# Second attention: its scores in five PSUM banks taken in turn, and the out-projection in the bank of the head sums

### Which function is being tuned?

```
x = x + L0_attn(ln(x)) + L0_moe(ln(x))           # x is (16, 256, 128): 32 tiles of 128 tokens
xn = ln(x)
qkv = xn @ W_qkv + b_qkv                         # 16 heads of 8
q, k = ln_per_head(q), ln_per_head(k)
scores = q @ k.T / sqrt(8)
scores[(col > row) | (row - col >= 64)] = -inf   # causal, window of 64
out = softmax(scores) @ v
x = x + (out @ W_out + b_out) + L1_ffn(xn)
```

### What was edited?

The eight score banks that a cycle needs (four of queries, four of keys) are taken in turn from five: 0, 1, 2, 3 and 6. Use n goes to bank n modulo 5 of that list, and TensorE waits for the reader of use n-5, where before it waited for the reader of use n-4. The out-projection's result moves from bank 6 to the free columns of bank 7. The instructions, their shapes and their order on each engine stay; only banks and waits differ.

```diff
-        outp, sumsT, denT = PA[:, 6, 0:D], PA[:, 7, 0:P], PA[:, 7, P:2 * P]
+        outp, sumsT, denT = PA[:, 7, 2 * P:2 * P + D], PA[:, 7, 0:P], PA[:, 7, P:2 * P]
+        SCORES = (0, 1, 2, 3, 6)
+        def query_use(x, g):
+            return (8 * x - 4 if x else 0) + g
+        def key_use(x, g):
+            return 8 * x + 8 + g
+        def query_bank(x, g):
+            return SCORES[query_use(x, g) % 5]
+        def key_bank(x, g):
+            return SCORES[key_use(x, g) % 5]
...
+            last_query, last_key = {}, {}
+            for x in range(NT):
+                for g in range(4):
+                    last_query[query_use(x, g)] = 4 * x + g + 1
+                    last_key[key_use(x, g)] = 4 * x + g + 1
+            def bank_free(use):
+                use -= 5
+                while use >= 0 and use not in last_query and use not in last_key:
+                    use -= 5
+                if use in last_query:
+                    pe.wait_ge(max_done, last_query[use])
+                elif use in last_key:
+                    pe.wait_ge(exp_done, last_key[use])
...
             def query_scores(x):
...
                 for g in range(4):
-                    wait(pe, exp_done, 4 * (x - 2) + g + 1)
-                    if x == 1:
-                        pe.wait_ge(max_done, g + 1)
-                    nc.tensor.matmul(PA[:, g].rearrange("p (r k) -> p r k", r=R), identb[:],
+                    bank_free(query_use(x, g))
+                    nc.tensor.matmul(PA[:, query_bank(x, g)].rearrange("p (r k) -> p r k", r=R), identb[:],
...
             def key_scores(x):
...
                 for g in range(4):
-                    wait(pe, max_done, 4 * min(x + 1, NT - 1) + g + 1)
-                    nc.tensor.matmul(PA[:, g].rearrange("p (r q) -> p r q", r=R), identb[:],
+                    bank_free(key_use(x, g))
+                    nc.tensor.matmul(PA[:, key_bank(x, g)].rearrange("p (r q) -> p r q", r=R), identb[:],
```

More of the change, by code:

```diff
@@ L1154, in query_scores @@
                             at = slice(32 * g, 32 * g + 32)
-                            last = nc.tensor.matmul(PA[q0:q0 + QW, g, r * P:(r + 1) * P], QT[x % 4][at, r, q0:q0 + QW],
+                            last = nc.tensor.matmul(PA[q0:q0 + QW, query_bank(x, g), r * P:(r + 1) * P], QT[x % 4][at, r, q0:q0 + QW],
                                                     KT[b % 3][at, w0:w0 + P], start=False, stop=(r == R - 1), skip_group_check=True)
@@ L1168, in key_scores @@
                     at = slice(32 * g, 32 * g + 32)
-                    nc.tensor.matmul(PA[:, g], const.onesb[at, :], MT[x % 2][at].rearrange("p r q -> p (r q)"),
+                    nc.tensor.matmul(PA[:, key_bank(x, g)], const.onesb[at, :], MT[x % 2][at].rearrange("p r q -> p (r q)"),
                                      start=False, stop=False, skip_group_check=True)
@@ L1174, in key_scores @@
                         at = slice(32 * g, 32 * g + 32)
-                        last = nc.tensor.matmul(PA[:, g].rearrange("p (r q) -> p r q", r=R)[:, :, q0:q0 + QW],
+                        last = nc.tensor.matmul(PA[:, key_bank(x, g)].rearrange("p (r q) -> p r q", r=R)[:, :, q0:q0 + QW],
                                                 KT[b % 3][at, w0:w0 + P], QT[x % 4][at, :, q0:q0 + QW],
@@ L1310, in exponentials @@
                     act.wait_ge(key_made, 4 * x + g + 1)
-                    nc.scalar.activation(PT[x % 2][:, g].rearrange("p r q -> p (r q)"), PA[:, g], ACT.Exp).then_inc(exp_done, 1)
+                    nc.scalar.activation(PT[x % 2][:, g].rearrange("p r q -> p (r q)"), PA[:, key_bank(x, g)], ACT.Exp).then_inc(exp_done, 1)
             def keep_max(x):
@@ L1367, in maximum @@
                     wait(dve, m_ready, x - 1)
-                    nc.vector.tensor_reduce(mx[x % 2][:, R * g:R * g + R], PA[:, g].rearrange("p (r k) -> p r k", r=R),
+                    nc.vector.tensor_reduce(mx[x % 2][:, R * g:R * g + R], PA[:, query_bank(x, g)].rearrange("p (r k) -> p r k", r=R),
                                             AX.X, ALU.max).then_inc(max_done, 1)
```

### What does the profiler show before the change?

How to read it: one execution, slowest core, us unless ns; L and a number is a source line. 1 busy time by engine, 2 the same in 40 slices (tenths; PEclk the granted TensorE clock), 3 DMA queues, 4 the chain that set the end, 5 groups by cost and what they waited for, 6 DMA issues and landing times. The chain is left out here.

```text
span 885.5 us, 27816 instructions
## 1 busy us (share of the span) xinstructions
PE 738.8 (83%) x9152; PEld 598.9 (68%) x9153; DVE 768.6 (87%) x1369; ACT 541.6 (61%) x1607; POOL 347.1 (39%) x350
## 2 busy tenths in 40 slices
PE   3997899999999879992469999999999947666675
PEld 2876899999999879981236666666665524555554
DVE  6779999999999999977959998999976546999995
ACT  4265778887788767871347777777776513344342
POOL 4048888888886001226777654451000000000000
PEclk9998999999999989995569999999999977999996
DMA  8914587787877857631111111110000000000000
GB/s 301 398 52 135 184 251 223 223 237 217 249 229 226 250 173 221 183 105 40 47 48 54 42 42 36 30 39 13 3 4 3 4 1 0 19 13 18 13 19 18
DMA packets 90556, 96.52 MB, mean 109 GB/s; under 512 B 12658, under 2 KB 63538, under 8 KB 90418
## 3 DMA queue, kind: packets, MB, share of 16 engines
q1 hardware_dynamic: 62354, 41.77, 15.5%
q10 hardware_dynamic: 19872, 36.18, 13.9%
q0 software_dynamic: 8192, 16.79, 5.9%
HBM read 65.34 MB, written 29.36 MB: 107 GB/s over the span
## 5 line engine op out<-in xcount | busy, mean ns | idle before, releaser
L414 POOL DMA_INDIRECT slot_x<-X,slot x128 | 188.3, 1471 | 77.6 <-DVEq L875 38.9
L725 ACT ACTIVATE z_hid<-banks,z_b1T 128x128 f32<-128x128 f32 x576 | 164.5, 374 | 31.4 <-PE banks L582 15.7
L593 PE MATMUL banks<-z_w2T,z_hid 128*128 x1152 | 154.1, 278 | 3.5 <-ACT z_hid L725 3.4
L582 PE MATMUL banks<-z_xT,z_w1s 128*128 128x128 f32 x1152 | 155.4, 279 | 0.0
L593 PEld LDWEIGHTS banks<-z_w2T,z_hid 128*128 128x128 f32 x1152 | 140.6, 193 | 5.5 <-issue 4.8
L582 PEld LDWEIGHTS banks<-z_xT,z_w1s 128*128 128x128 f32 x1152 | 143.4, 196 | 0.1
L1117 POOL DMA_INDIRECT Q<-slot_y,slot x120 | 116.6, 972 | 39.2 <-issue 34.0
L1368 DVE TENSOR_REDUCE a_mx<-banks 128x4 f32<-128x512 f32 x128 | 79.5, 683 | 32.0 <-PE banks L1155 29.8
L1311 ACT ACTIVATE a_PT<-banks 128x512 f32<-128x512 f32 x128 | 66.1, 603 | 22.0 <-PE banks L1175 22.0
L1303 ACT ACTIVATE a_ln<-a_mv,a_eps 128x33 f32<-128x33 f32 x36 | 11.6, 323 | 83.6 <-DVEq L1433 83.6
L1717 PE MATMUL banks<-K,f_xqT 128*128 128x352 f32 x128 | 45.7, 506 | 11.7 <-DVE f_hid L1638 11.2
(11 more groups left out here) (275 smaller groups left out, 1636.8 us busy)
## 6 DMA issues: line engine op xcount, KB each, us to landing
z_w1s<-in_w1T ACTq DMA_DIRECT2D x138, 256.0 KB
slot_x<-z_yo SPq DMA_DIRECT2D x18, 512.0 KB, 8.2
z_xin<-slot_x SPq DMA_DIRECT2D x144, 64.0 KB
slot_y<-z_yo SPq DMA_DIRECT2D x144, 64.0 KB
z_w2T<-in_w2T SPq DMA_DIRECT2D x4, 1024.0 KB, 13.6
XN<-in_L_attn_x SPq DMA_DIRECT2D x4, 512.0 KB, 6.0
slot_x<-X,slot POOLq DMA_INDIRECT x128
X<-in_L_attn_x SPq DMA_DIRECT2D x4, 512.0 KB, 8.4
```

Of the source, the lines that this page charges most:

```text
L414: nc.gpsimd.indirect_dma_start(out=slot_x, out_offset=bass.IndirectOffsetOnAxis(ap=slot[:, t, k:k + 1].bitcast(U32), axis=0), in_=X[:, t], ...
L582: last = nc.tensor.matmul(PA[:, UP[j % len(UP)], f * P:(f + 1) * P], w1s[:, j % NWB, f * P:(f + 1) * P], xT[:, j // 2 % 3, (j % 2) * P:(j ...
L593: last = nc.tensor.matmul(PA[:, 3 + u % 2, (j % 2) * D:(j % 2 + 1) * D], hid[:, j % NHID, f * P:(f + 1) * P], w2T[:, bass.ds(e, 1), f * D: ...
L725: last = nc.scalar.activation(hid[:, j % NHID, f * P:(f + 1) * P], PA[:, UP[j % len(UP)], f * P:(f + 1) * P], ACT.Gelu, bias=b1T[:, bass.d ...
```

### What were the times without the change?

| | |
|---|---|
| time, 3 runs | 886.0 us (884.95 to 888.16) |
| profiled execution: its time, its span | 887.24 us, 885.5 us |
| DVE busy | 768.6 us, 87% |
| PE busy | 738.8 us, 83% |
| ACT busy | 541.6 us, 61% |
| maximum reductions of `attention1` (first to last start) | 448.2 to 704.3 us |

### Faster or slower?

Run time went down by 0.62%.

The changed kernel takes 882.33 us in the median of 19 runs (879.82 to 885.59); the kernel before, timed beside it, 887.77 us (884.77 to 892.41). The ratio is 0.9938, 95% interval 0.9924 to 0.9952: 5.5 us faster, between 4.3 and 6.7 by the interval. The profiled execution spans 879.9 us, before 885.5 us.

A forecast was written before the change was run, and what follows sets the result against it. VectorE was taken as full in mid-stage, the loop through the score banks as the pace near the end. Gains of 3.6, 2.4 and 2.4 us, 8.4 in sum, less 1 us, gave 878.6 us, range 874.5 to 884.

The forecast's parts named there:

- The loop and its two parts: Near the stage's end, exponentials, query scores, maxima, key scores set the 7.84 us cycle; fifth bank takes 0.6 us off.
- the query side: Last query mask waits for the third exponential instead of the fourth: 0.5 us sooner, with 0.40 us of waiting shown.
- the key side's 0.36 us wait: Last key mask could start 0.62 us sooner, but waits only 0.36 us, much of it already inside the query gain.
- The last cycles: Last six cycles of the stage: 0.6 us each, 3.6 us in all, within VectorE's 16.6 us of waiting.
- The term for the middle and the filling: Before the last six cycles: about 20 mid cycles give 0.12 us each, some four filling or thinning cycles 0.6 each.
- The deduction of 1 us: Taken off the gain because the out-projection shares the head sums' bank and TensorE gets tighter: 1 us.
- the way to the other side: Shared bank slows VectorE's reads or TensorE's writes 0.3 us a cycle, 32 cycles, about 10 us: 888 us; slower: 0.05.

### Why was the prediction right, and which of its terms was wrong?

**The main cause: the fifth bank lets the next query scores start one exponential earlier, and near the end of the stage that is the loop that sets the pace.** There the cycle, from one tile's maxima to the next's, fell from 7.84 to 7.28 to 7.31 us in the last three cycles. With the query scores alone one bank early the kernel was 4.3 us faster than the kernel before (882.57 us), with a cycle of 7.35 us; with the key scores alone one bank early it stayed where it was (886.51 us, ratio 0.9991), with cycles of 7.77 to 7.80 us and one of 9.01. The full change gave 5.5 us, 887.77 to 882.33.

**The loop and its two parts were right.** The forecast was 0.6 us off the loop, 0.5 from the query side and most of the key side's 0.36 us wait worth nothing, as the head sums stand ahead of the key masks on TensorE. Measured: 0.49 and about 0.05 us, together 0.53 to 0.55. The two waits had nearly the same length, 0.40 and 0.36 us, and are worth ten to one.

**The last cycles gave 3.0 us and not 3.6.** The forecast counted six cycles. With the tiles' sets of maxima numbered from 0, the time from set 26 to set 31 is five of them, and it fell from 40.37 to 37.36 us. About 0.6 of the 3.0 is not the loop. TensorE stands still in the same row of matmuls in both kernels, with nothing to wait for that the profile shows, 1.07 us before (the first line) and 0.43 us after (the second):

```profile
672.24 0.58 PEld L1198 LDWEIGHTS banks<-a_PT,a_ones 128*32 128x32 f32 x19 [1.07 <-issue]
```

```profile
670.74 0.58 PEld L1227 LDWEIGHTS banks<-a_PT,a_ones 128*32 128x32 f32 x19 [0.43 <-issue]
```

With the query scores alone early the gap is 0.87 us, which is 0.4 of the 0.7 us by which that kernel takes longer over these cycles (38.05 us) than the full change.

**The term for the middle and the filling failed in its reason and its size.** The forecast took VectorE to be nearly full there and counted on getting back its waits, 0.12 us in each of 20 cycles and 0.6 us in each of four, 4.8 us. Measured: two cycles in mid-stage took 16.11 us before and 16.08 after, with the 0.2 us wait of VectorE still there. And a full VectorE is not what paces them: with three of the four additions of expert results that VectorE makes for each tile left out, 1.05 us of its work, it idled 0.99 us or more before each of the sets 9 to 24, and the cycle was still 7.96 us, or 8.01 and 8.32 in turn. The timeline of the changed kernel shows what TensorE stood for in such a cycle:

```profile
592.96 0.23 DVE L1407 SCALAR_TENSOR_TENSOR a_mst<-a_mx,a_mst 128x16 bf16<-128x16 f32 x1
...
593.40 0.95 DVE L1413 RECIPROCAL a_rden<-banks 128x128 f32<-128x128 f32 x1
...
593.49 0.14 PEld L1244 LDWEIGHTS banks<-ident,XN 128*128 128x128 f32 x1 [0.33 <-issue]
...
594.41 0.28 DVE L1418 TENSOR_TENSOR a_attT<-banks,a_rden 128x128 f32<-128x128 f32 x1
...
594.75 0.30 PEld L1267 LDWEIGHTS banks<-K,a_attT 128*128 128x128 f32 x2 [0.56 <-DVE a_attT L1418]
...
594.96 0.64 PEld L1177 LDWEIGHTS banks<-K,identb 128*128 128x128 bf16 x4
...
596.03 0.97 PEld L1184 LDWEIGHTS banks<-a_KT,a_QT 32*64 32x64 f32 x64 [0.42 <-issue]
```

The low part of the maxima (592.96) comes late on VectorE and lets the turning on TensorE begin (593.49); the division of the head sums (594.41) lets the out-projection begin (594.75), and the query masks stand behind it in TensorE's order. They find all their banks free. In the kernel before, the last of them did wait for its bank, and the query scores behind it began here:

```profile
595.96 0.10 PEld L1148 LDWEIGHTS banks<-K,identb 128*128 128x128 bf16 x1 [0.37 <-ACT a_PT L1311]
596.28 0.96 PEld L1155 LDWEIGHTS banks<-a_KT,a_QT 32*64 32x64 f32 x64 [0.23 <-issue]
```

But that is a wait of the weight load. The four masks' matmuls took 1.08 us there and 1.03 us after the change, so TensorE was busy with those before it meanwhile. From the out-projection's load to that of the query scores it is 1.33 us before (594.95 to 596.28) and 1.28 us after (594.75 to 596.03). A wait of 0.37 us was worth 0.05. So the way from one set of maxima to the next leads through VectorE's order, the turning or the out-projection, and the query scores, and no score bank is on it. VectorE's own instructions, from the maxima to the division, are 5.4 of the 8.1 us of this way; what is not on it are the expert additions behind them. That no other wait ends later is read from the timelines; a kernel with the out-projection put elsewhere in the order was not tried.

What the middle did give in the traces is 1.5 us from set 2 to set 26 (196.31 to 194.85), and its cause is not settled. The two other kernels with early query scores and all expert additions take 194.66 and 194.85 us, the one with only the out-projection moved and the one with early key scores and no added wait 196.77 and 196.52. But with three of the four expert additions left out, and the query scores early too, it is 196.20. The 1.5 us is the balance of single cycles: from set 5 to set 6 it fell from 9.01 to 8.13 us, where the kernel before has a gap of 0.67 us put down to issue, while from set 7 to set 8 it rose from 8.13 to 8.65, where the changed kernel has one of 0.77. The cycle from set 25 to set 26, where the loop through the banks takes over, fell from 8.51 to 7.97 us, but it took only 8.16 us with nothing but the out-projection moved. The filling gave nothing: 17.59 us from set 0 to set 2 before, 17.63 after.

**The deduction of 1 us, and the way to the other side, a slower VectorE or TensorE on the shared bank, did not come.** With only the out-projection moved the kernel took 887.92 us against 888.08 us. In the cycle shown above the two engines do not meet in that bank: VectorE takes the reciprocal of the denominators, adds the out-projection of the tile before and scales the sums, one after the other, and only then does TensorE write the next result. The Trainium skill, page PSUM — Partial Sum Buffer, section PSUM bank collisions raise a hardware error, says that two engines must be kept apart by bank and group of 32 partitions, not by address. The waits of this kernel already do that, and the trace agrees: the reciprocal of this cycle starts at 593.40 us, the scaling at 594.41, and the out-projection's load only at 594.75.

**The balance.** Forecast 8.4 less 1.0, so 7.4 us; measured 5.5, of which the traces place 1.5 in the middle and 3.0 in the last cycles. It was luck that the deduction, which did not come, brought the sum nearer to what was measured. The time itself came out 3.7 us above the 878.6 forecast, 1.8 of them because the kernel before measured 887.8 us this time and not 886.0. The rest is not settled: from set 31 to the last layer the spans differ by up to 1.7 us (18.58 to 20.25) between kernels, in no order that fits the change, and go with TensorE's granted clock: 19.8 to 20.25 us where it is 0.91 or 0.92, 18.58 to 19.3 us where it is 0.97 to 1.00. In the trace of the kernel before, the granted clock fell in that stretch. The stretches below are 710 to 714 and 714 to 722 us, and the last three columns are the clock, the DMA share and GB/s:

```profile
710.00:714.00 4.00, 4.00 (x60) 2.58 (x54) 1.30 (x3) 0.00 (x0) 0.00 (x0) 0.65 0.00 0
714.00:722.00 8.00, 3.44 (x112) 2.46 (x104) 1.59 (x4) 2.06 (x4) 0.00 (x0) 1.00 0.01 2
```

At 0.65, much of the four microseconds ran at the lower level of 1.2 GHz, after 1.8 us in which TensorE had nothing to do (up to 708.82). The changed kernel stands still as long at the same point, 1.78 us up to 705.14, and its clock stays at 1.00; why only one of them lost it is not known. From the head sums' start to the key masks' start it took 3.07 us there (708.82 to 711.89), and 1.88 us in the changed kernel's trace (705.14 to 707.02).

### What carries over to other kernels?

Before another buffer, follow the loop through the buffers and ask for each of its waits whether the engine would have been free earlier: near the end of the stage two waits of 0.40 and 0.36 us were worth 0.49 and 0.05 us, and in mid-stage one of 0.37 us was worth 0.05. An engine that looks full need not set the pace; a loop of several engines in fixed order can be exactly as long as its work, and only taking work away tells the two apart. And when a wait is put back to test it, replace one rather than add one, since an added wait is also an added instruction: with 91 of them on TensorE one kernel here was 5.8 us slower.

### What had not been expected of the hardware

**Added waits that held nothing back went with lost time.** Two kernels with early query scores differ in whether the older, stronger wait replaces the newer one or stands beside it (and in the first mask of each set, where only the second kernel has it): 882.57 us with 27815 instructions in the trace, 885.68 us with 27912. For early key scores it is 886.51 us with 27815 and 892.34 us with 27906. The weaker of two waits in a row holds nothing back that the stronger does not. Against the kernel before, timed beside each, the added instructions went with 1.5 parts in a thousand in the one case (ratios 0.9951 and 0.9966, whose intervals overlap, so that no loss is shown) and 6.6 in the other (0.9991 and 1.0057, whose intervals do not).

**TensorE stalls with nothing to wait for, and at the same instruction.** Between two matmuls of one group it stood 1.07 us in the kernel before, in the cycle from set 27 to set 28, behind the 13th of the 32 weight loads for the denominators. The gap is behind the same load in all six kernels without added waits: 1.07 us before, 0.71 with only the out-projection moved, 1.08 with early key scores, 0.87 with early query scores, 0.43 in the full change and 0.45 in the full change with three of the four expert additions left out. In the two kernels with waits added it stands 39 matmuls earlier, behind the 38th of the 64 loads ahead of these, 0.36 and 0.86 us long. With their loads 39 matmuls are 78 instructions, and three added waits a tile over 26 tiles are 78 as well (an estimate from the 97 and 91 instructions that the whole kernels have more). So the place of this gap goes with the number of instructions that TensorE has had, and added waits move the gaps to other matmuls; that may be how the 91 waits cost more than the 97, which is not shown. The longest gap of these traces, 1.41 us, is in the kernel with waits added for the key scores. The Trainium skill, page Runtime: NRT & Kernel Launch, section Instruction fetch mechanics, says that each engine fetches its own instructions ahead in blocks of 256 and that this is mostly hidden. Gaps of that kind would move when instructions are added, as this one does, but no run here shows that fetching is their cause.
